# A relational graph layer on one core: gathered rows moved from GpSimd to column copies, and the node tiles' steps regrouped

## The diff under test

Six tiles of a superstep instead of five are kept off POOL: one by row DMAs, as before, and five by column copies. DVE copies two whole tiles (8 chunks, before 6) and ACT three (12 chunks, before 10). The address expressions of three columns are lowered together ahead of their three copies. ACT passes both node tiles' GELU, then both square roots, then both affine steps, with column chunks between; DVE's reciprocal and the final steps move to the last two groups. ACT, not DVE, zeroes the freed part of the accumulator. M and the relation products, four instructions each, become one. The loops over supersteps carry a hint for the backward branch, the read of the 11 window offsets leaves out its run-time range check, and SyncE loads the node rows of the next superstep right behind the stores of this one.

```diff
-    APART = 3
+    APART = 2
...
-    COL_TILES = ((6, GT - 1), (7, GT - 1), (10, GT - 2), (10, GT - 1))
+    COL_TILES = ((5, GT - 2), (5, GT - 1), (8, GT - 2), (9, GT - 1), (10, GT - 1))
...
-    DVE_CHUNKS = [(0, c) for c in range(CHUNKS)] + [(2, 0), (2, 1)]
-    ACT_CHUNKS = [(1, c) for c in range(CHUNKS)] + [(2, 2), (2, 3)] + [(3, c) for c in range(CHUNKS)]
+    DVE_TILES, ACT_TILES = (0, 3), (1, 2, 4)
+    DVE_CHUNKS = [(i, c) for i in DVE_TILES for c in range(CHUNKS)]
+    ACT_CHUNKS = [(i, c) for i in ACT_TILES for c in range(CHUNKS)]
+    TURNS = ((4, (0, 1)), (7, (2,)), (8, (3,)), (10, (4,)))
+    NEV = len(TURNS)
+    NCT = len(COL_TILES)
+    FUSE = 3
     NDC, NAC = len(DVE_CHUNKS), len(ACT_CHUNKS)
+    assert sorted(i for _, tiles in TURNS for i in tiles) == list(range(NCT))
+    OFF = 16
...
-                sp.dma_start(col_dve[0:1, 0:P], edges(s, COL_TILES[0], 0, P)).then_inc(s_colsd, 16)
-                sp.dma_start(col_dve[0:1, P:P + 2 * LOADS], edges(s, COL_TILES[2], 0, 2 * LOADS)).then_inc(s_colsd, 16)
-                sp.dma_start(col_act[0:1, 0:P], edges(s, COL_TILES[1], 0, P)).then_inc(s_colsa, 16)
-                sp.dma_start(col_act[0:1, P:P + 2 * LOADS],
-                             edges(s, COL_TILES[2], 2 * LOADS, 2 * LOADS)).then_inc(s_colsa, 16)
-                sp.dma_start(col_act[0:1, P + 2 * LOADS:2 * P + 2 * LOADS],
-                             edges(s, COL_TILES[3], 0, P)).then_inc(s_colsa, 16)
+                for n, i in enumerate(DVE_TILES):
+                    sp.dma_start(col_dve[0:1, n * P:(n + 1) * P], edges(s, COL_TILES[i], 0, P)).then_inc(s_colsd, 16)
+                for n, i in enumerate(ACT_TILES):
+                    sp.dma_start(col_act[0:1, n * P:(n + 1) * P], edges(s, COL_TILES[i], 0, P)).then_inc(s_colsa, 16)
...
+                for q, rows in PAIR:
+                    sp_load_nt(sp, q, q * P, rows)
                 sp_load_nt(sp, REST, NPAIR * STEP, REST_N)
                 sp.wait_ge(s_rtab, 16)
+
+                def store_and_load(s):
+
+                    for q, rows in PAIR:
+                        sp_store_nt(sp, q, s - 1, s * STEP - STEP + q * P, rows)
+                        sp_load_nt(sp, q, s * STEP + q * P, rows)
+
                 for s in range(1, COL0):
-                    for q, rows in PAIR:
-                        sp_load_nt(sp, q, s * STEP - STEP + q * P, rows)
                     for k in range(BLOCKS):
                         if s == (BUILD - 1 if k < STAGES else BUILD):
                             load_block(k)
-                    for q, rows in PAIR:
-                        sp_store_nt(sp, q, s - 1, s * STEP - STEP + q * P, rows)
-                    for q, rows in PAIR:
-                        sp.wait_ge(s_out[q], s * 16)
-                with sp.Fori(COL0, S_LAST) as s:
+                    store_and_load(s)
+                with nc.Fori(COL0, S_LAST, engines=[mybir.EngineType.SP], hint_back_edge=True) as s:
                     list_columns(s)
                     list_rows(s)
-                    for q, rows in PAIR:
-                        sp_load_nt(sp, q, s * STEP - STEP + q * P, rows)
                     hold(sp, s_agg, s * SG - SG + (SP_TILE[0] + 1))
                     fetch_rows(s)
-                    for q, rows in PAIR:
-                        sp_store_nt(sp, q, s - 1, s * STEP - STEP + q * P, rows)
-                    for q, rows in PAIR:
-                        hold(sp, s_out[q], s * 16)
-
-                sp_node_tiles(sp, S_LAST - 1, (S_LAST - 1) * STEP, PAIR)
+                    store_and_load(s)
+                for q, rows in PAIR:
+                    sp_store_nt(sp, q, S_LAST - 1, (S_LAST - 1) * STEP + q * P, rows)
...
+                for n, (at, tiles) in enumerate(TURNS):
+                    if j == at:
+                        for i in tiles:
+                            if i in DVE_TILES:
+                                hold(pe, s_cold, (s - COL0) * NDC + CHUNKS * (DVE_TILES.index(i) + 1))
+                            else:
+                                hold(pe, s_cola, (s - COL0) * NAC + CHUNKS * (ACT_TILES.index(i) + 1))
+                        if n:
+                            hold(pe, s_ev, (s - COL0) * NEV + n)
+                        for place, i in enumerate(tiles):
+                            turn_columns(i, place)
...
+        def act_std(act, q, k, rows):
             act.wait_ge(s_nrm[q], k * 5 + 2)
             nc.scalar.activation(rstd_nt[q][0:rows, :], mv_nt[q][0:rows, 1:2], ACT.Sqrt,
                                  bias=eps_sb[0:rows, :]).then_inc(s_nrm[q], 1)
 
-        def act_affine(act, q, k, rows):
-
+        def act_affine(act, q, k, rows, stored=False):
+
+            if stored:
+                act.wait_ge(s_out[q], k * 16)
...
+                act.wait_ge(s_shift, s * 3 + 5)
+                nc.scalar.activation(acc[:, :, AW - STEP:AW],
+                                     ones[:, 0:1].unsqueeze(2).to_broadcast([P, KB, STEP]),
+                                     ACT.Copy, scale=0.0).then_inc(s_shift, 1)
...
+                        if k % FUSE == 0:
+                            for a in at[k:k + FUSE]:
+                                act.lower_ap(hT[:, :, bass.ds(a, 1)])
                         e = c * LOADS + k
                         done = nc.scalar.copy(gT[i][:, :, e:e + 1], hT[:, :, bass.ds(at[k], 1)])
...
-                act_affine(act, 0, s - 1, P)
-                copy_columns(s, 8, NAC)
+                copy_columns(s, 8, 9)
                 act_gelu(act, 1, s - 1, P)
-                act_affine(act, 1, s - 1, P)
+                copy_columns(s, 9, 11)
+                act_std(act, 0, s - 1, P)
+                act_std(act, 1, s - 1, P)
+                copy_columns(s, 11, NAC)
+                act_affine(act, 0, s - 1, P, True)
+                act_affine(act, 1, s - 1, P, True)
...
-                with act.Fori(COL0, S_LAST - 1) as s:
+                with nc.Fori(COL0, S_LAST - 1, engines=[mybir.EngineType.Activation], hint_back_edge=True) as s:
...
+        def dve_scale(dve, q, k, rows):
+
             dve.wait_ge(s_nrm[q], k * 5 + 3)
             nc.vector.reciprocal(rstd_nt[q][0:rows, :], rstd_nt[q][0:rows, :]).then_inc(s_nrm[q], 1)
...
-                for b in range(NB):
-                    last = nc.vector.tensor_tensor(typ_comp[:, 0:ST, b, :], typ_is[:, 0:ST, :],
-                                                   w_comp[:, b:b + 1, :].to_broadcast([P, ST, NR]), ALU.mult)
-                last.then_inc(s_coef, 1)
+                nc.vector.tensor_tensor(typ_comp[:, 0:ST, :, :],
+                                        typ_is[:, 0:ST, :].unsqueeze(2).to_broadcast([P, ST, NB, NR]),
+                                        w_comp.unsqueeze(1).to_broadcast([P, ST, NB, NR]),
+                                        ALU.mult).then_inc(s_coef, 1)
...
-                for b in range(NB):
-                    last = nc.vector.tensor_tensor(M[:, j % MS, :, b, :], here[:, :, :],
-                                                   w_coef[:, j * GT:(j + 1) * GT, b].unsqueeze(2)
-                                                   .to_broadcast([P, GT, WIN]), ALU.mult)
-                last.then_inc(s_M, 1)
+                nc.vector.tensor_tensor(M[:, j % MS, :, :, :],
+                                        here[:, :, :].unsqueeze(2).to_broadcast([P, GT, NB, WIN]),
+                                        w_coef[:, j * GT:(j + 1) * GT, :].unsqueeze(3)
+                                        .to_broadcast([P, GT, NB, WIN]), ALU.mult).then_inc(s_M, 1)
...
-                nc.vector.tensor_copy(offs_i[:, :], offs[0:1, :])
+                nc.vector.tensor_copy(offs_i[:, 0:S_LAST * OFF].rearrange("p (s j) -> p s j", j=OFF)[:, :, 0:SG],
+                                      offs[0:1, 0:S_LAST * SG].rearrange("p (s j) -> p s j", j=SG))
+                nc.vector.tensor_copy(offs_i[:, S_LAST * OFF:S_LAST * OFF + LAST_G], offs[0:1, S_LAST * SG:NG])
...
+                for n, (at, tiles) in enumerate(TURNS):
+                    if j == at:
+                        hold(dve, s_tp, (s - COL0) * NCT + sum(len(t) for _, t in TURNS[:n + 1]))
+                        g, t = COL_TILES[tiles[0]]
+                        nc.vector.tensor_copy(rows_at(s, g)[:, t:t + len(tiles), :].rearrange("p t d -> p (t d)"),
+                                              p_out[REST][:, 0:len(tiles) * D]).then_inc(s_ev, 1)
...
-                    offs_i[0:1, bass.ds(s * SG, groups)], engines=[mybir.EngineType.DVE],
-                    min_val=0, max_val=AW - WIN)
+                    offs_i[0:1, bass.ds(s * OFF, groups)], engines=[mybir.EngineType.DVE],
+                    min_val=0, max_val=AW - WIN,
+                    skip_runtime_bounds_check_because="this branch is taken where all of them are in range")
...
+                            if not with_columns(s):
+                                dve_scale(dve, q, s - 1, P)
```

(50 more changed lines are left out.)

## The program it belongs to

```python
h = relu(layernorm(x))
W = einsum('rb,bio->rio', comp, basis)
msgs = einsum('ni,rio->nro', h, W)[src, edge_type]
agg = segment_sum(msgs, dst, num_segments=6250)
z = gelu(agg + h @ loop_w + h_bias + h)
out = x + layernorm(z) * ln_gamma + ln_beta
```

## The kernel as it stood

| | before |
|---|---|
| median of 3 runs | 2004.69 us |
| profiled execution | 2003.46 us |
| its span | 2001.2 us |
| granted TensorE clock, mean | 0.832 |
| TensorE matmul busy | 1329.2 us, 66% |
| DVE busy | 1361.0 us, 68% |
| ACT busy | 1032.3 us, 52% |
| POOL busy | 1427.9 us, 71% |
| ACT table loads | 49 and 49, 1283 ns each |

### One profiled run, no edit

How to read it: one execution, slowest core, us unless ns; L and a number is a source line. 1 busy time by engine, 2 the same in 40 slices (tenths; PEclk the granted TensorE clock), 3 DMA queues, 4 the chain that set the end, 5 groups by cost and what they waited for, 6 DMA issues and landing times.

```text
span 2001.2 us, 54157 instructions
## 1 busy us (share of the span) xinstructions
PE 1329.2 (66%) x7933; PEld 1190.6 (59%) x7933; DVE 1361.0 (68%) x6581; ACT 1032.3 (52%) x7302; POOL 1427.9 (71%) x1529
## 2 busy tenths in 40 slices
PE   2377877667666676676666767666667577566676
PEld 1375666556565665665556656566566566565565
DVE  6874267767667676676676766766767667677674
ACT  5643245645545556455455564554555545545553
POOL 7777777777777777777677677777776777767761
PEclk7698889888887888887978977878778878897888
DMA  9635643443433434433334344343343433433431
GB/s 340 227 106 161 181 123 111 122 124 111 121 117 106 118 105 115 120 107 115 109 109 121 102 119 118 106 116 115 108 117 101 122 114 108 119 106 114 118 102 41
DMA packets 115792, 245.84 MB, mean 123 GB/s; under 512 B 30673, under 2 KB 65202, under 8 KB 115456
## 3 DMA queue, kind: packets, MB, share of 16 engines
q0 software_dynamic: 72320, 197.53, 34.2%
q1 hardware_dynamic: 41876, 39.05, 6.2%
q10 hardware_dynamic: 1260, 6.40, 0.8%
HBM read 230.05 MB, written 12.81 MB: 121 GB/s over the span
## 4 chain that ended last, share of the span: by engine, by line
DVE 39%; issue 31%; DVEq 9%; PE 8%; ACT 8%; DMA 2%; ACTq 2%; SPq 1%
DVE early L1248 15%; DVE M L1141 7%; DVEq L1267 5%; ACT early L935 5%; PE p_sum L709 4%; DVE here L1130 4%; DVE acc L1234 3%; DVE typ_comp L1117 2%; DVEq L1243 2%; DVE acc L1311 2%; PE p_out L656 2%; ACTq L930 1%; ACT y_nt L835 1%; DVE bn_g L1074 1%; DMA early<-h_table 1%
## 5 line engine op out<-in xcount | busy, mean ns | idle before, releaser
L587 POOL DMA_INDIRECT gath<-h_table,src_now x1441 | 1362.2, 945 | 511.0 <-issue 423.6
L709 PE MATMUL p_sum<-M,gath 128*128 128x128 f32 x6400 | 976.3, 323 | 342.7 <-DVE M L1141 236.7
L709 PEld LDWEIGHTS p_sum<-M,gath 128*128 128x128 f32 x6400 | 936.0, 235 | 389.3 <-DVE M L1141 266.3
L935 ACT COPY early<-hT 128x2 f32 x6720 | 666.2, 190 | 446.1 <-issue 437.4
L1248 DVE TENSOR_TENSOR early<-hT,p_wide 128x2 f32<-128x2 f32 x4032 | 482.1, 158 | 155.7 <-issue 155.7
L1141 DVE TENSOR_TENSOR M<-here,p_wide 128x192 f32<-128x192 f32 x1076 | 309.0, 349 | 9.3
L1234 DVE TENSOR_TENSOR acc<-acc,p_sum 128x256 f32 x269 | 111.9, 416 | 176.4 <-PE p_sum L709 175.3
L656 PE MATMUL p_out<-basis_sb,acc 128*128 128x256 f32 (+1 forms) x784 | 180.4, 384 | 19.6 <-DVE acc L1234 19.3
L1130 DVE TENSOR_TENSOR here<-dloc,p_wide 128x192 f32<-128x192 f32 x269 | 94.1, 350 | 145.8 <-issue 145.7
L656 PEld LDWEIGHTS p_out<-basis_sb,acc 128*128 128x128 f32 (+1 forms) x784 | 148.4, 191 | 46.9 <-issue 26.0
L829 ACT ACTIVATE rstd_nt<-mv_nt,eps_sb 128x1 f32<-128x1 f32 (+1 forms) x49 | 14.4, 295 | 285.0 <-DVE mv_nt L1050 279.6
(11 more groups left out here) (112 smaller groups left out, 658.5 us busy)
## 6 DMA issues: line engine op xcount, KB each, us to landing
gath<-h_table SPq DMA_DIRECT2D x2688, 1.0 KB
gath<-h_table,src_now POOLq DMA_INDIRECT x1441
hT<-in_x SPq DMA_DIRECT2D x8, 768.0 KB, 10.3
h_table<-hT ACTq DMA_DIRECT2D x8, 768.0 KB, 7.4
x_nt<-in_x SPq DMA_DIRECT2D x48, 128.0 KB, 2.2
h_nt<-h_table SPq DMA_DIRECT2D x48, 128.0 KB, 3.2
early<-h_table SPq DMA_DIRECT2D x48, 128.0 KB, 3.6
out<-y_nt SPq DMA_DIRECT2D x48, 128.0 KB, 2.0
```

The source lines that it names most:

```text
L587: pool.indirect_dma_start(to, None, table, bass.IndirectOffsetOnAxis(ap=index, axis=0)).then_inc(semaphore, 16)
L709: last = nc.tensor.matmul(p_sum[j % MS][:, half * P:(half + 1) * P], rows_at(s, j)[:, t, half * P:(half + 1) * P], M[:, j % MS, t, :, :].r ...
L935: done = nc.scalar.copy(gT[i][:, :, e:e + 1], hT[:, :, bass.ds(at[k], 1)])
```

## Timing with the edit

New time over old: 1.0487, so slower.

The changed kernel takes 2105.75 us (2097.65 to 2106.46) where the kernel before, run beside it, takes 2005.2 us: a ratio of 1.0487, with a 95% interval from 1.0457 to 1.0517. It is 5% slower; 1940 us was forecast. The profiled execution has a span of 2103.7 us, and its mean granted TensorE clock is 0.803 against 0.832.

A forecast was written before the change was run, and what follows sets the result against it. With POOL's floor at 74.2 us and DVE and ACT each at 72 to 76 us of own work, it expected 76.7 us a superstep, 3.1 less, times 21: 65 us. It predicted 1940 us, between 1890 and 1985.

The forecast's parts named there:

- DVE's and ACT's work at 72 to 76 us a superstep: DVE and ACT, after additions and savings, each end near where they were, at 72 to 76 us of own work.
- POOL's floor at 74.2 us: POOL, nearly full at 1.24 us a gather, drops by one gather a superstep, to 74.2 us.
- The forecast's own rival: ACT's columns, other work, turned tile, last group and shift form one serial loop; about 2025 us; slower by over 0.3%: 0.09.
- The wait that was to go: On ACT, the wait ahead of the square roots goes: 279.6 us in all, about 11.7 us a superstep.
- The stall that was to close: DVE's long stall behind ACT before the last groups should mostly close; no separate size given.
- the expected gain: Per superstep with columns, 3.1 us less, times 21: 65 us.
- about 2 was said: On DVE, M as one instruction saves about 2 us, an estimate from the 12.6 us of 44.
- 4 us were to go: On DVE, 4 us go of the 6 us around the loop's end and the offsets' read.
- 40.5 was said: DVE's column copies: 256 columns take 40.5 us a superstep, 10.1 more than its 192 did.
- 63.2 was said: ACT's column copies: 384 columns take 63.2 us a superstep, 10.5 more than its 320 did.

## Afterwards

### Why the prediction was wrong

**The main cause.** The change put the final steps of both node tiles (four small DVE operations, which give the results that SyncE stores) behind the flush of a superstep's last group, in which DVE adds that group's sums to the accumulator; in the kernel before even the second tile's stood ahead of it. SyncE's one queue waits for these results. Only behind them does it issue two stores, four loads, the column lists and 128 row DMAs (48 us of issue) for the next superstep of 11 groups, whose first column chunks (of 32 columns each) need the lists and whose group 8 needs the rows. Two closed ways ran through that queue: results, list, first chunk, the turns (TensorE's transposes of copied columns into rows), results; and results, rows, group 8, results. With these final steps alone moved ahead of the last flush, into the 5.3 us in which DVE only waited for TensorE, the kernel went from 2105.75 to 2003.8 us, level with the kernel before in the same runs (ratio 1.0008, 0.9999 to 1.0018). So their place is worth the whole loss of 102 us.

With nothing but SyncE's lists moved ahead of its stores and loads it took 2043.8 us, 62 us less, and the idle time ahead of DVE's first chunk fell from 4.9 to 2.0 us; that edit started the rows 1.6 us sooner as well. The other 40 us are 1.9 us a superstep. DVE's timeline of the changed kernel puts the larger part down to the four operations themselves: they take 1.7 us (1205.59 to 1207.25 us) of the way from the last flush to the first chunk, and leave it when they move. No run divides these parts.

**The step that failed: adding up each engine's own work.** The forecast set DVE's and ACT's work at 72 to 76 us a superstep, found POOL's floor at 74.2 us, and concluded 76.7 us. That sum has no term for the way from one superstep's results through SyncE's queue to the next superstep's columns and rows: it puts that way at nothing, without a reason, and SyncE has no row in the table of busy time either. The runs showed 102 us for the place of the results, 62 of them by SyncE's order alone. The trace of the kernel before had the answer:

```profile
1080.85 48.15 SPq L505 DMA_DIRECT2D gath<-h_table  x128
1131.12 21.10 SPq L415 DMA_DIRECT2D out<-y_nt  x2
1154.43 0.28 SPq L486 DMA_DIRECT2D xr<-in_src  x1
```
```profile
1136.10 2.84 PE L709 MATMUL p_sum<-M,gath 128*128 128x128 f32 x24
```
```profile
1151.40 0.42 DVE L1065 TENSOR_TENSOR y_nt<-y_nt,p_out 128x256 f32<-128x256 f32 x1
1151.74 0.41 DVE L1234 TENSOR_TENSOR acc<-acc,p_sum 128x256 f32 x1
```

Its SyncE issued the rows for 48 of 80 us, began on lists and rows only after both results were stored (the second at 1152.2 us), and had about 5 us in hand when group 8 began at 1136.1 us, counting 2 us for the last row to land. The forecast's own rival, one serial loop of over 80 us through ACT's last chunk and about 2025 us, had the right shape and the wrong engine: with ACT's GELU moved so that the last chunks came first, the kernel still took 2103.3 us.

**The wait that was to go only moved.** Taking away ACT's wait ahead of the square roots was counted as 11.7 us a superstep. That wait did fall from 279.6 to 12.2 us in all, but the wait ahead of the GELU grew from 69.3 to 246.7 us and that ahead of the accumulator's shift from 27.4 to 132.2 us. These three waits together come to 376 us before and 391 us after. The term was no gain, and moving the second GELU alone did not change the time (2103.3 us), so it is not the loss either.

**The stall that was to close opened elsewhere.** The forecast let DVE's long wait before the last groups mostly close. But TensorE takes its work in order, and the turn of a tile was put ahead of a group that doesn't need it, right behind DVE's last chunk for it. TensorE then stood 12.8 and 8.3 us ahead of groups 4 and 8, and DVE afterwards waited for sums whose weights it had made long before; DVE's steps over these two groups grew from 13.6 to 21.6 us together. With the turns a group later, and the results as late as ever, the kernel took only 28 us less, because group 8 then waited 11.3 us for the row DMAs. With the results early and the turns as they were, the steps with turns are 11.2 us longer than in the kernel before and the other steps 11.8 us shorter, which leaves the two kernels level. So by the steps this hand-over uses up the expected gain, and the late results turn it into a loss. That the turns' place alone costs the gain is not shown: with turns, lists, GELU and results all moved the kernel took 1902.5 us, and these edits were not divided. That this is below the 1940 us forecast does not bear the forecast out, as it is another kernel.

**The sizes of the work were not the fault.** M, the weight matrices of a group, takes 954 ns as one instruction where four took 1.15 us, 2.1 us a superstep less; about 2 was said. The offsets' read and the loop's end cost DVE 2.0 us of idle, not 6.6; 4 us were to go. POOL's 60 gathers are 75 us in the kernel of 1902.5 us, where POOL is nearly full; 74.2 was said. The columns were priced too high: DVE's 256 take 36.5 us in a superstep of the changed kernel, about 2.8 of it the wait for the list, where 40.5 was said, and ACT's 384 take 58.2 us, about 7 of it that wait, where 63.2 was said. The forecast took the old cost of a column and left out what lowering three addresses together would save. With less work than was said the kernel was still 5% slower: the sum was over the wrong thing, as closed rings of waits, not the fullest engine, set the time.

The Trainium skill (DMA: Bandwidth & Descriptors, Anatomy of one DMA — SWDGE (gpsimd) path) says that DMA engines don't wait on semaphores, and that any such wait happens on the issuing sequencer before dispatch. The trace agrees: SyncE stood 737.1 us in all for DVE's results (642.7 us in the kernel before), and lists and rows that need no result stood behind that wait.

### What to carry to other kernels

Before moving a step to a later place, follow what it releases, through every queue that issues DMAs in order, to the next pass of the loop: a closed ring of waits sets the period even when no engine is over 70% busy. A wait for results should be the last thing in a DMA queue, behind whatever the next pass needs and doesn't depend on them; here the lists were moved ahead of the stores only, and putting them ahead of the wait itself was not run. When one wait is removed and the time hardly moves, look for the second that ended at nearly the same moment, and take both away before you give a theory up.

### What the runs showed of the hardware

With the address expressions of three columns lowered together, both engines' chunks take less time; no run has that edit alone, but it is the only one inside the copies' loop. On DVE the 32 copies of a chunk take 2.55 us, where 3.81 us were needed, with 1.25 us, not 1.0, ahead of them. On ACT the copies take the same 3.12 us, but only 1.0 us, not 1.8, lies ahead of them, so that its chunks come every 4.1 us, not 4.9 or more.

SyncE issues a row DMA with a register address every 0.38 us (128 in 48.1 to 48.5 us, in every kernel here). That is cheap while nothing hangs on it, and the longest piece of the ring through group 8 when something does.

A switch of ACT's tables costs 1.28 us here: the load to the square root's table starts 0.02 us after the last copy, and the square root 0.02 us after the load (1188.15, 1.28 and 1189.45 us in the changed kernel). The Trainium skill (ScalarE: Activation LUTs, What ACT_TABLE_LOAD costs) gives about 1283 ns for the load, which agrees, and a drain of some 1380 ns beside it, which this trace doesn't show; here the measurement decides.
